# Tail matrices as raw units instead of a stored split, a new order of the last stage, real projections first

**Profile.** How to read it: one execution, slowest core, us unless ns; L and a number is a source line. 1 busy time by engine, 2 the same in 40 slices (tenths; PEclk the granted TensorE clock), 3 DMA queues, 4 the chain that set the end, 5 groups by cost and what they waited for, 6 DMA issues and landing times.

```text
span 3062.1 us, 38456 instructions
## 1 busy us (share of the span) xinstructions
PE 2964.0 (97%) x14480; PEld 2499.3 (82%) x14480; DVE 1646.4 (54%) x1984; ACT 1169.0 (38%) x1530; POOL 296.7 (10%) x353
## 2 busy tenths in 40 slices
PE   8999999999999999999999999999999999999697
PEld 7888888888888888888788788889989888787576
DVE  4346353432336535333276656746756636896993
ACT  3235222532224432442132222345445524454584
POOL 4000000000000000001110000023223210000000
PEclk9999999999999999999999999989999999999898
DMA  4223244464322234445754323264554476666311
GB/s 168 96 89 103 96 143 145 132 199 144 103 96 97 96 104 150 144 145 185 190 172 147 75 56 91 54 166 128 154 155 129 136 235 227 206 213 220 124 39 14
DMA packets 257955, 410.92 MB, mean 134 GB/s; under 512 B 19632, under 2 KB 183760, under 8 KB 256672
## 3 DMA queue, kind: packets, MB, share of 16 engines
q1 hardware_dynamic: 221088, 291.03, 31.0%
q0 software_dynamic: 34384, 117.89, 11.6%
q10 hardware_dynamic: 2352, 0.17, 0.1%
HBM read 314.64 MB, written 94.38 MB: 134 GB/s over the span
## 4 chain that ended last, share of the span: by engine, by line
PE 92%; DVE 3%; issue 2%; DMA 1%; ACT 1%; SPq 1%; POOL 0%; DVEq 0%; ACTq 0%; POOLq 0%
PE acc L412 24%; PE acc L413 24%; PE acc L414 24%; PE stat L412 6%; PE stat L413 5%; PE stat L414 5%; PE stat L619 3%; SPq L538 0%; PE stat L917 0%; DVE sq L2048 0%; DMA raw<-in_late_units 0%; DMA pre<-in_x_units 0%; DMA ri<-ri_scr 0%; DMA x_part<-top_scr 0%; PE stat L1402 0%
## 5 line engine op out<-in xcount | busy, mean ns | idle before, releaser
L168 DVE TENSOR_TENSOR ws<-raw,ws 128x1024 fp32r<-128x1024 f32 x270 | 319.9, 1222 | 737.2 <-ACT ws L163 737.0
L163 ACT CAST ws<-raw 128x1024 fp32r<-128x1024 f32 x272 | 273.9, 1052 | 816.0 <-PE acc L414 755.5
L412 PE MATMUL acc<-x,ws 128*128 128x512 f32 x1152 | 450.1, 391 | 9.4 <-DVE x L318 9.4
L413 PE MATMUL acc<-x,ws 128*128 128x512 f32 x1152 | 449.0, 390 | 0.0
L414 PE MATMUL acc<-x,ws 128*128 128x512 f32 x1152 | 448.9, 390 | 0.0
L412 PE MATMUL acc<-h,ws 128*128 128x512 f32 x1024 | 399.4, 390 | 0.0
L414 PE MATMUL acc<-h,ws 128*128 128x512 f32 x1024 | 398.5, 389 | 0.0
L413 PE MATMUL acc<-h,ws 128*128 128x512 f32 x1024 | 398.5, 389 | 0.0
L412 PEld LDWEIGHTS acc<-x,ws 128*128 128x128 f32 x1152 | 216.7, 188 | 55.2 <-issue 9.3
L413 PEld LDWEIGHTS acc<-x,ws 128*128 128x128 f32 x1152 | 216.8, 188 | 45.3 <-issue 0.5
L414 PEld LDWEIGHTS acc<-x,ws 128*128 128x128 f32 x1152 | 216.7, 188 | 45.0
(11 more groups left out here) (195 smaller groups left out, 5145.2 us busy)
## 6 DMA issues: line engine op xcount, KB each, us to landing
raw<-in_w_units SPq DMA_DIRECT2D x272, 512.0 KB, 4.2
h<-s_scr SPq DMA_DIRECT2D x256, 256.0 KB, 5.1
s_scr<-tmp POOLq DMA_DIRECT2D x128, 256.0 KB, 4.0
h<-a_scr SPq DMA_DIRECT2D x64, 512.0 KB, 7.0
a_scr<-raw POOLq DMA_DIRECT2D x48, 512.0 KB, 4.9
raw<-in_late_units SPq DMA_DIRECT2D x43, 512.0 KB, 5.5
ri_scr<-stage POOLq DMA_DIRECT2D x32, 512.0 KB, 7.5
ri<-ri_scr POOLq DMA_DIRECT2D x16, 1024.0 KB, 6.9
```

The lines of the kernel that those rows point to most:

```text
L163: nc.scalar.copy(dst[0], m.raw[:, k, :]).then_inc(s.hi_done, 1)
L168: nc.vector.tensor_tensor(dst[1], m.raw[:, k, :], dst[0].bitcast(F32), ALU.subtract).then_inc(s.lo_done, 1)
L412: nc.tensor.matmul(out, stationary[0], moving[0], start=start, stop=False)
L413: nc.tensor.matmul(out, stationary[0], moving[1], start=False, stop=False)
```

**Timings so far.**

- time, median of 3 runs: 3069.22 us (3067.66 to 3069.73)
- the profiled execution: 3063.93 us, its span 3062.1 us
- PE busy: 2964.0 us (97%)
- DVE busy: 1646.4 us (54%)
- ACT busy: 1169.0 us (38%)
- mean granted TensorE clock: 0.984
- one cut of a unit, ACT / DVE (mean): 1052 ns / 1222 ns

**Task.**

```python
sr = enc(er_W1, ..., er_W2, er_b2)      # (B, 4, 512): layer norm, gelu, second layer
si = enc(ei_W1, ..., ei_W2, ei_b2)
qr = heads(sr @ Wq_r.T + bq_r);  qi = heads(si @ Wq_i.T + bq_i)
kr = heads(sr @ Wk_r.T + bk_r);  ki = heads(si @ Wk_i.T + bk_i)
# ... scores, softmax of the magnitude, values, output projection: attn_r, attn_i
R = einsum('bnd,ned->bne', attn_r, int_Wr) - einsum('bnd,ned->bne', attn_i, int_Wi)
I = einsum('bnd,ned->bne', attn_r, int_Wi) + einsum('bnd,ned->bne', attn_i, int_Wr)
# f[i, j] = cos(phase(i) - phase(j)) * strength[i, j]
sup_r = einsum('bijd,bjd->bd', f, R);  sup_i = einsum('bijd,bjd->bd', f, I)
norm = sqrt(sum(sup_r ** 2 + sup_i ** 2) + 1e-08);  sup_r, sup_i = sup_r / norm, sup_i / norm
mr = sup_r @ meas_Mr.T - sup_i @ meas_Mi.T
mi = sup_r @ meas_Mi.T + sup_i @ meas_Mr.T
amp = sqrt(mr ** 2 + mi ** 2)
z = gelu(_ln(amp @ post_W.T + post_b, post_g, post_be))
h = relu(concatenate([z, r_x]) @ W_top1 + b_top1)
y = relu(h @ W_top2 + b_top2) @ W_top3
```

**Modification.**

1. The split is removed: no cuts and stores in the first eight steps of the scores, no `split_scr`. The four tail matrices are loaded raw (8 units of 512 KB instead of 8 loads of 1,024 KB) and are cut in the last stage, in their slots of `x`.
2. The cut of the last matrix (`last_cut`, top2) waits for 30 interference tiles instead of 32, with its place in the `h` buffer exchanged with that of `h1_t`, and comes later in the order.
3. The order of loads, stores and of ScalarE's, VectorE's, TensorE's and GpSimd's work in the last stage is new.
4. In the scores, the two real projections (query, key) come first, then the two imaginary ones; TensorE's loop over the steps is unrolled.

```diff
+REAL_FIRST = (0, 2, 1, 3)
...
-                pair(pair_of(half, job, 4 + n, n), io.x_units, X_UNITS * (half + 1) + 2 * n)
+                pair(pair_of(half, job, 4 + n, n), io.x_units,
+                     X_UNITS * (half + 1) + 2 * (n if half + 1 < HALVES else REAL_FIRST[n]))
...
-MATRICES = [(0, QR, "q_r"), (1, QI, "q_i"), (2, KR, "k_r"), (3, KI, "k_i")]
+MATRICES = [(0, QR, "q_r"), (1, KR, "k_r"), (2, QI, "q_i"), (3, KI, "k_i")]
...
-            if j == 0 and mat < 2:
-                loaded = (s.r_tile_loaded, s.i_tile_loaded)[mat]
+            if j == 0 and mat % 2 == 0:
+                loaded = (s.r_tile_loaded, s.i_tile_loaded)[mat // 2]
...
-                mv = [view[:, mat % 2, part, c, :] for part in range(2)]
+                mv = [view[:, mat // 2, part, c, :] for part in range(2)]
...
-    rolled(pe, STEPS_Q // 8, 8, step, 1)
-
-
-def split_hi(nc, act, m, s, u):
-    act.wait_ge(s.split_raw, 16 * (u + 1))
-    if u:
-        act.wait_ge(s.split_stored, 32 * u)
-    nc.scalar.copy(m.raw[:, 1, :].bitcast(F32R), m.raw[:, 0, :]).then_inc(s.split_hi, 1)
...
+    for n in range(STEPS_Q):
+        step(*divmod(n, 8), n + 1 < STEPS_Q)
...
-LATE_ORDER = list(range(4)) + [4 + 2 * N_OF[step] + mat for step in LOADING for mat in range(2)] + [M_FIRST + 4]
-SPLIT = 4
-SPLIT_SLOTS = (2, 3, 0, 1)
+LATE_ORDER = list(range(4)) + [4 + 2 * N_OF[step] + mat for step in LOADING for mat in range(2)] + [M_FIRST + k for k in range(5)]
...
-    def load_split(mat):
-        sp.wait_ge(s.i_done, I_TILES - 2 if mat < 2 else I_TILES)
-        for part in range(2):
-            at = 2 * SPLIT_SLOTS[mat]
-            sp.dma_start(m.x[:, part, at * UNIT:(at + 2) * UNIT].bitcast(F32), io.split_scr[mat, part]).then_inc(s.split_loaded[max(mat - 1, 0)], 16)
...
-    load_unit(M_AT, 0)
-    load_split(0)
-    load_split(1)
+    load_unit(stream_place(I_STEPS) + 0, 0)
+    load_unit(stream_place(I_STEPS) + 0, 1)
+    load_unit(stream_place(I_STEPS) + 1, 0)
+    load_unit(stream_place(I_STEPS) + 1, 1)
+    load_unit(M_AT + 2, 0)
+    load_unit(M_AT + 2, 1)
+    load_unit(M_AT + 3, 0)
+    load_unit(M_AT + 3, 1)
+    load_unit(M_AT + 4, 0)
     load_rows()
-    load_split(2)
-    load_split(3)
...
+    def post_cut(k):
+        act.wait_ge(s.i_done, I_TILES)
+        cut_hi(nc, act, m, s, raw_uses(M_AT + 2), matrix_slot(m, 0, k), k)
+
+    def top_cut(k):
+        act.wait_ge(s.i_done, I_TILES)
+        cut_hi(nc, act, m, s, raw_uses(M_AT + 3), matrix_slot(m, 1, k), k)
+
     def last_cut():
-        act.wait_ge(s.i_done, I_TILES)
-        cut_hi(nc, act, m, s, raw_uses(M_AT), [m.top2[:, part, :] for part in range(2)], 0)
+        act.wait_ge(s.i_done, I_TILES - 2)
+        cut_hi(nc, act, m, s, raw_uses(M_AT + 4), [m.top2[:, part, :] for part in range(2)], 0)
...
```

TensorE's order there:

```diff
+    turn(2)
     interfere(11, 0)
-    turn(2)
     interfere(11, 1)
     interfere(12, 0)
     interfere(12, 1)
+    turn(3)
     interfere(13, 0)
-    turn(3)
     interfere(13, 1)
     interfere(14, 0)
     interfere(14, 1)
+    turn(4)
     interfere(15, 0)
     interfere(15, 1)
-    turn(4)
     measure(0, (0, 1))
     measure(0, (2,))
     measure(1, (0, 1))
+    turn_amp(0)
     measure(1, (2,))
-    turn_amp(0)
-    post(0)
     measure(2, (0, 1))
     turn(5)
+    post(0)
...
```

More of the change, by code:

```diff
@@ L1352, in final_sync @@
     load_unit(stream_place(14) + 0, 0)
+    load_unit(stream_place(14) + 0, 1)
     load_quarter(12)
-    load_unit(stream_place(14) + 0, 1)
     load_quarter(13)
@@ L1452, in post @@
     def post(x):
-        pe.wait_ge(s.split_loaded[1], 32)
+        pe.wait_ge(s.lo_done, (LATE_PAIR + M_AT + 3) * 2)
         pe.wait_ge(s.amp_lo, x + 1)
@@ L1460, in top @@
     def top(x):
-        pe.wait_ge(s.split_loaded[2], 32)
+        pe.wait_ge(s.lo_done, (LATE_PAIR + M_AT + 4) * 2)
         pe.wait_ge(s.z_lo, x + 1)
@@ L1529, in final_tensor @@
     turn_z(0)
-    measure(3, (2,))
+    measure(4, (0, 1))
     post(1)
     top(0)
-    measure(4, (0, 1))
+    measure(3, (2,))
     turn_h1(0)
-    measure(4, (2,))
     turn_amp(2)
     turn_z(1)
-    last_top(0)
+    measure(4, (2,))
     post(2)
     turn(6)
+    measure(5, (0, 1))
+    last_top(0)
+    measure(5, (2,))
+    turn_amp(3)
     top(1)
-    measure(5, (0, 1))
+    measure(6, (0, 1))
     turn_h1(1)
-    turn_amp(3)
     turn_z(2)
-    measure(5, (2,))
     post(3)
+    measure(6, (2,))
+    last_top(1)
     top(2)
-    measure(6, (0, 1))
     turn_amp(4)
     turn_z(3)
-    last_top(1)
-    measure(6, (2,))
     turn_h1(2)
     post(4)
+    turn(7)
     top(3)
     last_top(2)
+    measure(7, (0, 1))
+    turn_h1(3)
+    turn_z(4)
     turn_amp(5)
-    turn_z(4)
+    measure(7, (2,))
+    top(4)
     post(5)
[L1561 to L1564, removed]
+    last_top(3)
+    turn_h1(4)
+    turn_amp(6)
     turn_z(5)
-    turn_amp(6)
-    measure(7, (2,))
-    last_top(3)
+    last_top(4)
     post(6)
-    turn_h1(4)
     top(5)
-    last_top(4)
+    turn_h1(5)
     turn_amp(7)
     turn_z(6)
-    turn_h1(5)
+    last_top(5)
     post(7)
-    last_top(5)
     top(6)
@@ L1738, in final_scalar @@
     take_imag(1)
+    late_cut(2, 0, 1)
     take_product(2)
-    late_cut(2, 0, 1)
     take_imag(2)
@@ L1762, in final_scalar @@
     squares(1)
+    first_terms(0)
     guess(1)
@@ L1777, in final_scalar @@
     take_imag(11)
+    guess(2)
     late_cut(7, 0, 1)
-    guess(2)
     first_terms(1)
     last_terms(1)
+    late_cut(7, 1, 0)
     take_product(12)
     take_imag(12)
-    late_cut(7, 1, 0)
     late_cut(7, 1, 1)
     norm(0)
+    squares(3)
     take_product(13)
+    sup_hi(0)
     take_imag(13)
-    sup_hi(0)
-    squares(3)
+    guess(3)
     first_terms(2)
+    last_terms(2)
     take_product(14)
-    last_terms(2)
     take_imag(14)
-    guess(3)
     take_product(15)
@@ L1799, in final_scalar @@
     first_terms(3)
+    guess(4)
+    last_terms(3)
     take_product(16)
-    last_terms(3)
     take_imag(16)
-    guess(4)
+    norm(1)
+    squares(5)
     take_product(17)
@@ L1806, in final_scalar @@
     take_imag(17)
+    first_terms(4)
     late_cut(10, 0, 1)
-    norm(1)
-    squares(5)
+    last_terms(4)
+    guess(5)
     sup_hi(1)
+    late_cut(10, 1, 0)
     take_product(18)
+    late_cut(10, 1, 1)
     take_imag(18)
[L1813 to L1817, removed]
+    squares(6)
     take_product(19)
@@ L1821, in final_scalar @@
     late_cut(11, 0, 1)
+    first_terms(5)
+    last_terms(5)
     take_product(20)
+    late_cut(11, 1, 0)
     take_imag(20)
-    squares(6)
-    late_cut(11, 1, 0)
     late_cut(11, 1, 1)
-    first_terms(5)
     guess(6)
     take_product(21)
-    last_terms(5)
+    norm(2)
     take_imag(21)
+    squares(7)
+    sup_hi(2)
+    guess(7)
+    first_terms(6)
     take_product(22)
-    norm(2)
+    last_terms(6)
     take_imag(22)
-    sup_hi(2)
-    squares(7)
-    first_terms(6)
     take_product(23)
-    last_terms(6)
     take_imag(23)
-    guess(7)
+    squares(8)
+    first_terms(7)
+    guess(8)
+    last_terms(7)
     take_product(24)
     take_imag(24)
-    squares(8)
-    guess(8)
+    norm(3)
     take_product(25)
-    first_terms(7)
+    late_cut(14, 0, 0)
     take_imag(25)
-    last_terms(7)
-    late_cut(14, 0, 0)
     late_cut(14, 0, 1)
[L1852 to L1855, removed]
     sup_hi(3)
     squares(9)
[L1858 to L1861, removed]
     first_terms(8)
@@ L1864, in final_scalar @@
     guess(9)
+    late_cut(14, 1, 0)
+    take_product(26)
+    late_cut(14, 1, 1)
+    take_imag(26)
+    take_product(27)
+    take_imag(27)
+    squares(10)
+    guess(10)
+    first_terms(9)
+    late_cut(15, 0, 0)
+    last_terms(9)
     late_cut(15, 0, 1)
@@ L1868, in final_scalar @@
     late_cut(15, 1, 0)
-    squares(10)
+    late_cut(15, 1, 1)
     take_product(29)
-    late_cut(15, 1, 1)
+    norm(4)
     take_imag(29)
[L1873 to L1876, removed]
+    sup_hi(4)
+    squares(11)
+    late_cut(I_STEPS, 0, 0)
+    late_cut(I_STEPS, 0, 1)
+    guess(11)
+    first_terms(10)
     take_product(30)
+    last_terms(10)
     take_imag(30)
-    norm(4)
+    late_cut(I_STEPS, 1, 0)
+    late_cut(I_STEPS, 1, 1)
     take_product(31)
     take_imag(31)
[L1882 to L1886, removed]
-    measure_i(0)
[L1888 to L1893, removed]
+    post_cut(0)
+    squares(12)
+    post_cut(1)
+    top_cut(0)
+    guess(12)
+    first_terms(11)
+    measure_r(0)
+    last_terms(11)
+    measured_square(0)
+    measure_i(0)
+    top_cut(1)
     amplitude(0)
-    measure_i(1)
+    last_cut()
     measure_r(1)
     amp_hi(0)
+    measured_square(1)
     norm(5)
-    measured_square(1)
+    measure_i(1)
     amplitude(1)
@@ L1903, in final_scalar @@
     sup_hi(5)
+    first_terms(12)
+    measured_square(2)
+    last_terms(12)
     deviation(0)
-    first_terms(12)
+    guess(13)
+    standardise(0)
     measure_i(2)
[L1907 to L1911, removed]
     measure_r(3)
     amp_hi(1)
+    gelu(0)
+    measured_square(3)
     z_hi(0)
-    measure_i(3)
```

(425 more changed lines are left out.)

24 lines of the change are left out of this document (7 added, 17 removed).

**After the run.** Change in run time: -1.1%.

| | before | after |
|---|---|---|
| time, median (lowest to highest) | 3068.44 us (3066.79 to 3069.73) | 3032.86 us (3031.87 to 3035.86) |
| span of the profiled execution | 3062.1 us | 3030.2 us |
| PE busy | 2964.0 us | 2956.3 us |
| DVE busy | 1646.4 us | 1645.3 us |
| mean granted TensorE clock | 0.984 | 0.989 |

Both medians are of four executions. The ratio is 0.9886, with a 95% interval of 0.9869 to 0.9903: faster by 35.6 us by the medians. Helpers stand four lines lower in the changed file: L167 is the cut on ScalarE (was L163), L172 the cut on VectorE (was L168), L416 to L418 are `product` (were L412 to L414). A `take` is the subtraction with which VectorE finishes the real part of an interference tile (L2011 before, L2004 after).

A forecast was written before the change was run, and what follows sets the result against it. The prediction took TensorE to bound the kernel nearly everywhere except around the end of the last stage's interference matmuls, with VectorE the limit there afterwards. Terms 22 + 3 + 2 = 27 us gave 3042 us, range 3026 to 3058.

The forecast's parts named there:

- both of TensorE's long waits: End of the last stage's interference matmuls: waits of 13.7 and 13.6 us behind the last matrix's cut; most of 27.3 us goes.
- VectorE as the limit afterwards: Last stage, once the stall goes: VectorE is then the limit, busy 47.2 and 48.4 us of the 50 us windows after it.
- The size of the last stage's gain, put at 22 us: Last stage: stall removed, five cuts where VectorE waited or at its start, orders closer packed before it; 22 us gained.
- some 8 us: Last stage: the gain with VectorE alone as limit, 17.9 us of stall removed against about 10 us more cuts.
- closer packed orders: Last stage: orders closer packed before VectorE's stall, one reason for putting the stage at 22 us; no size of its own.
- The raw units as a price: Last stage: nine units cut instead of one, about 8 x 1.22 = 10 us more of VectorE; five cuts fall in slack.
- The way in which the prediction could have failed: Last stage: raw units through two buffers wait some 5 us each, measurement 25 to 35 us late, about 3077 us; slower 0.06.
- The split's removal: First scores steps: removing the split gives nothing, since TensorE doesn't wait there; 8 MB of split loads become 4 MB raw.
- Real projections first, put at 3 us: Start of the scores: real key projection, 12 matmuls of 0.23 us, fills 3 us of TensorE's 7.6 us wait for tiles.
- Unrolling the loop, put at 2 us: Scores: unrolling TensorE's loop may remove its 3.6 us wait on nothing shown; counted as 2 us.
- the 5 predicted: Scores part as a whole: 3 us from the real key projection and 2 us from the unrolled loop.

**Why the prediction of about 27 us of gain was right, and where its terms were off.**

**The main cause.** Of the 35.6 us gained, most lie in the last stage: 28.8 of the 31.9 us between the two traces. They come from the new program order there, in which VectorE, which takes its instructions in order, no longer stands behind waits that its next work doesn't need. One such wait is shown from both sides. In the kernel before, ScalarE's half of the last matrix's cut waited 18.5 us for the 32nd interference tile and VectorE's half 17.9 us for ScalarE, while pieces of the superposition were ready. Moving that one cut alone, with all else as before, gave a ratio of 0.9950, about 15 us; putting a wait for the 32nd tile back into the changed kernel cost 13 us (0.9886 to 0.9927). The rest of the new order is shown as a whole: on top of the moved cut, with the split kept and the old scores, it gave 0.9888, another 19 us by the ratios, give or take 9. What went with it in the traces are VectorE's waits at its takes of the interference tiles, from 2600 us on: 21.9 us at ten of them before, 23.5 us at twelve with the cut moved alone, 2.7 us at two with the new order, none in the changed kernel. That these waits are what the 19 us consist of is argued from this and was not tested by itself. The Trainium skill, page "TensorE: Matmul & The Clock Gate", section "Architectural detail: the array is 16× 32×32, not 1× 128×128", calls ScalarE's and VectorE's queues strict FIFO. The trace agrees: with the wait put back on ScalarE, both engines stood for 14.9 us with other work behind it.

**The stall and TensorE's two waits behind it.** The prediction took the wait at the last matrix's cut for the cause of both of TensorE's long waits, 13.7 us before a transpose of the superposition and 13.6 us before the second tile's measurement, 27.3 us together, and expected most of them to go. The mechanism was right for the first, which went when the cut alone was moved. But the second wasn't the stall's: it was then still 12.7 us, as VectorE had two pieces of the superposition ahead of the subtraction that TensorE waited for. With the new order, in which that subtraction comes earlier, it was 3.5 us without the raw units and 9.2 us over two waits with them.

**VectorE as the limit afterwards.** The prediction held that with the stall gone VectorE would bound the stretch around and behind the end of the interference matmuls. Right: from 2800 to 2950 us it is busy for 144.2 of 150 us after the change.

**The size of the last stage's gain, put at 22 us.** This term was too small: it is 28.8 us in the traces. Nor was it a sum: with VectorE alone as the limit the prediction came to some 8 us, and the step from there to 22 us had no figures, so that the total fell near the measured one is in part luck. The prediction named "closer packed orders" and gave them no term of their own; VectorE's waits over the whole stage are not in it. The 21.9 us at its takes stood in the trace of the kernel before. The last addition of the superposition now comes 474.7 us after the first take instead of 516.9 us, 42.2 us sooner. Of these, 13.4 us are given back behind it, where 82.4 us are left instead of 69.0, as 324 matmuls come after it and not 272. Of the 28.8 us, 23.7 are idle time of TensorE (64.7 to 41.0 us) and 5.1 are busy time, at a granted clock of 0.97 instead of 0.95; the prediction had no term for the clock.

**The raw units as a price.** The prediction put eight more cuts of 1.22 us each on VectorE, up to 10 us, and set five of the nine cuts that are now there into its slack. Right in kind: VectorE is busy for 428.5 us of the last stage with the cuts and for 420.1 us in the same order without them, 8.4 us more. What that costs in time isn't settled. Without the raw units the last stage was 6.6 us shorter in the trace (549.9 against 556.5 us) and the whole 5.5 us by the ratios (0.9888 against 0.9906), but kernels with the same last stage differ by 3.9 us in their traces, and the intervals of the two ratios overlap. The way in which the prediction could have failed, raw units arriving late through two buffers and a measurement 25 to 35 us late, did not come: TensorE waited 1.3 us for a cut.

**The split's removal.** The prediction gave nothing for no longer splitting the four matrices in the first scores steps, and rightly: TensorE was busy for all of 1530 to 1740 us before and after. The loads of the split parts cost nothing in the last stage either: with their bytes cut to a thirty-second the ratio was 0.9999.

**Real projections first, put at 3 us.** Wrong. The prediction let the real key projection fill 3 us of TensorE's wait for the imaginary tile, and took that wait for the last one there. The projection does fill a part of it (7.6 to 5.8 us), but TensorE's next step needs VectorE's first low part, and VectorE waits for the load of `select` (15.5 us before, 16.8 us after). It began that part at 1518.7 us before and at 1520.2 us after, and TensorE now waits 3.3 us for it. With the old order in the changed kernel TensorE waited 6.4 us for the tile and 2.4 us for VectorE, 8.8 us against 9.1 us with the new. In the three runs with real projections first, the first scores began at 1533.7, 1533.7 and 1534.9 us; in the five without, at 1530.8 to 1532.7 us. So the order gives nothing and may cost 1 to 3 us.

**Unrolling the loop, put at 2 us.** Too small. From the first scores to the first take of the last stage it is 945.4 to 948.5 us in six runs with the loop rolled, and 939.4 and 939.7 us in the two without: 6 to 9 us, of which 3.9 to 5.6 us are waits put down to issue. For the rest there is the lower clock behind them: in the kernel before, some 15 matmuls started 0.43 us apart instead of 0.23 us, which makes 3 us by an estimate from their starts in its trace. Rolling the loop alone again cost 4.6 us by the ratios. So the whole scores part gave 3.1 us by the two traces and 6 us by the ratios with and without it, against the 5 predicted: near, but by luck, as one term was too large and the other too small. The Trainium skill, page "Runtime: NRT & Kernel Launch", section "Instruction fetch mechanics", says that a taken branch to a target outside the fetched pages holds the engine until its page is fetched. The trace agrees so far as it goes: the wait is at one place, near 1750 us, where the loop of 8 steps goes back once, ends on nothing that the profile shows, and comes and goes with the loop. That it is instruction fetch was not measured.

**What stays open.** Which of the many swaps in the new order matters was not tried; the run shows the order as a whole. The 19 us for it come from ratios whose intervals are 0.2% to each side. The price of the raw units is open too: the order with the split kept and the old scores was as fast as the whole change, 0.9888 against 0.9886, so a kernel with that order, the split and the unrolled loop might be the fastest; it was not run.

**What to carry to other kernels.**

Before moving work on the busiest engine, list the in-order waits of the engine that feeds it over the whole stage, not only the longest: a wait that the consumer's data do not ask for, placed ahead of ready work, can cost most of its length once that engine is the limit (here 13 to 15 us for stalls of 14.9 to 17.9 us). A transfer that lands late beside busy DMA engines may only have been issued late; look for what its issue waited for, and cut its neighbours' bytes to be sure (here the gap stayed at 31.5 us with half of the DMA traffic gone, and fell to 13.7 us when VectorE came sooner). And a wait that is shortened is worth only the distance to the next one that ends there, here that of `select` behind that of the tile.

**What the runs showed of the hardware that was not expected.**

One step back in TensorE's rolled loop of 8 steps cost 3.6 to 4.3 us of standing, and the clock behind it added to the price (6 to 9 us in all): in the 20 us window around it the granted clock was 0.83 in the kernel before and 1.00 with the loop unrolled, with matmuls of 512 columns starting 0.43 us apart at the lower of the two levels (1.2 GHz) where they start 0.23 us apart at 2.4 GHz.
